# Two batches in the loop body of a graph-attention layer, and one batch written out behind the loop

## The chip, the cores and the metric

One core of a Trainium2 chip runs the whole program. The metric is the device time of one execution in microseconds; the time shown for a kernel is the median of its runs.

## The reference, cut to what matters

Two layers over x of 8 batches x 2048 rows x 256 features, float32, with one adjacency matrix of 2048 x 2048. Each layer's result is added to its input and normalised. Layer 0 is attention with four heads, whose softmax is taken anew in each of 8 segments of 256 keys:

```python
q = (x @ Wq.T + bq).reshape(B, N, H, Dh).transpose(0, 2, 1, 3)      # k and v likewise
scores = jnp.einsum('bhnd,bhjcd->bhnjc', q, kc) / jnp.sqrt(Dh)      # kc: k in 8 segments of 256
scores = jnp.where(mask == 0, -10.0, jnp.clip(scores, -10.0, 10.0))
attn = jax.nn.softmax(scores, axis=-1)                              # within a segment
ctx = jnp.einsum('bhnjc,bhjcd->bhnd', attn, vc)
out = layernorm(ctx @ Wo.T + bo + x) * gamma + beta
x = layernorm(x + out)
```

Layer 1 is a graph attention with a leaky ReLU and a softmax over all neighbours. It has a loop over pairs of batches of its own, which the change leaves as it is.

## The kernel before, in words

Layer 0 (`layer0`) is written once per engine, in one block, and the engines meet through semaphores alone. A batch is cut into four chunks c of 512 query rows (`NC` = 4), a chunk into 16 tiles of 128 keys (`JB`), taken two at a time as a segment: eight steps of two tiles in each chunk. For a tile, PE multiplies keys and queries into sc_ps (`scores`, L477), DVE clips and masks them into probs (L854), ACT takes the exponential (L378), POOL adds the two tiles of a segment (L275), PE forms the denominators (L484) and the context (L490), and DVE multiplies the context with the inverted denominator (`normalise`, L777): into ctx_t for the first segment of a chunk, into seg_ctx for the others, which POOL adds to ctx_t. The work on a segment ends two steps (`LAG`) behind its scores, so ctx_t is written in the third step of its chunk. The output projection, the residual and the two normalisations of a chunk lie in the following one or two chunks. The projections q, k and v of the following batch are placed among the scores by two tables, `uses` and `NEXT`; those of the following batch are issued from the end of a batch on, and `more` says whether there is one. A projection shares PE's array with the context products, in `pair_with` and `pair_with_two`; without one it is `pair_alone`.

The order in time on every engine is set by `run` (L100): a prologue, chunks 0 and 1 of batch 0 written out, a loop `Fori` (L104) with B - 1 = 7 iterations, and chunks 2 and 3 of the last batch with a tail. One iteration takes chunks 2 and 3 of batch i and chunks 0 and 1 of batch i + 1. So the loop turns between chunk 1 and chunk 2. The engines have a loop counter each; at the end of the body each one compares and branches for itself. A batch is named by a pair (i, s), loop counter and offset. What a wait counts up to is worked out by `count` from that pair: within the loop it is a value of the counter's register plus a number, outside it is a number. `batch_of` gives the part of a tensor in HBM that belongs to a batch. `following` and `back` give neighbouring batches, chunks and segments.

SP issues the loads and stores: in chunk 2 it reloads x_cols (2 MB, the transposed input of the following batch, L233) once PE has made the last q projection, and in every chunk it loads x_rows and stores a finished chunk.

The waits on PE: `scores` waits for s_read (DVE has read the bank), `sums_ready` for POOL's sums and ACT's logarithm, `contexts_ready` for DVE's and ACT's results, `other_rows_done` for matmuls of PE itself.

Of the kernel before, what the change touches and what calls it, by code (L numbers as in the profile page):

```python
# [35 lines left out]
def layer0(nc, x, xT, adjT, wqT, wkT, wvT, woT, bq, bk, bv, bo, gamma, beta, clip_hi, x1):  # L36
    B, N, F = x.shape
# [3 lines left out]
    JB = N // P  # L41
    NC = N // CW
    T = CW // P
# [3 lines left out]
    HALVES = DH // QUAD  # L47
    LIM = CLIP * DH ** 0.5
    SJ = SEG // P
# [3 lines left out]
    AHEAD = RING // SJ  # L53
    TO = T // 2
    VU = JB // 2
    assert SJ == 2 and NC == 4 and JB == 16 and B >= 2 and HALVES == 2 and T == 4


    uses = {0: ("v", 2), 1: ("k", 3, 0), 2: ("k", 3, 1), 3: ("q", 1, 0), 4: ("v", 3), 9: ("q", 1, 1), 10: ("v", 4),
# [13 lines left out]

    def count(b, per, n=0):
        i, s = b
        return i * per + (s * per + n)

    def batch_of(d, b):
        return d[b[0] + b[1]] if b[1] else d[b[0]]

    def following(b):
        return b[0], b[1] + 1
# [4 lines left out]
    def use_number(b, n, more):  # L87
        skipped = 0 if more else sum(other < n for other in NEXT)
        return count(b, PRJ, FIRST + order.index(n) - skipped)

    def second_number(b, n, more):
        skipped = 0 if more else sum(other < n for other in NEXT if other % 2)
        return count(b, len(SECOND), SECOND.index(n) - skipped)
# [6 lines left out]
    def run(engine, prologue, chunk, tail):  # L100
        prologue()
        for c in range(2):
            chunk((0, 0), c, c, True)
        with engine.Fori(0, B - 1) as i:  # L104
            for s, c in ((0, 2), (0, 3), (1, 0), (1, 1)):
                chunk((i, s), c, 2, True)
        for c in (2, 3):
            chunk((B - 1, 0), c, 2, False)
        tail((B - 1, 0))

    with ExitStack() as ctx:
        def sb(name, shape, dt=F32):
# [95 lines left out]
        def _(sp):  # L208
# [10 lines left out]
            def load_rows(b, c):  # L219
                sp.wait_ge(s_xfree, count(b, NC, c + 1))  # L220
                sp.dma_start(x_rows[:, c % 2, :, :], batch_of(x, b)[c * CW:(c + 1) * CW, :]
                             .rearrange("(t p) f -> p t f", p=P)).then_inc(s_x[c % 2], 16)

            def store_x1(b, c):
                sp.wait_ge(s_n[1], count(b, NC * T, (c + 1) * T))
                sp.sem_inc(s_stored, 1)
                sp.dma_start(batch_of(x1, b)[c * CW:(c + 1) * CW, :].rearrange("(t p) f -> p t f", p=P),
                             res[:, c % 2, :, :]).then_inc(s_x1[c % 2], 16)

            def chunk(b, c, prev, more):  # L230
                if c == 2 and more:
                    sp.wait_ge(s_prj, use_number(b, LAST_Q, more) + 1)
                    sp.dma_start(x_cols[:, :, :], batch_of(xT, following(b))  # L233
                                 .rearrange("(k p) n -> p k n", p=P)).then_inc(s_xT, 16)
                load_rows(b, c)
                if prev == 2:
                    store_x1(*back(b, c - 2, NC))

            def tail(b):
                store_x1(b, NC - 2)  # L240
                store_x1(b, NC - 1)
                for s in s_x1:
                    sp.wait_ge(s, 16 + 16 * B * NC // 2)

            run(sp, lambda: None, chunk, tail)

        @block.gpsimd
        def _(pool):
# [54 lines left out]
            def tail(b):  # L303
# [6 lines left out]
                inverse_deviation(b, NC - 1, 1)  # L310

            run(pool, lambda: None, chunk, tail)

        @block.scalar
        def _(act):
# [89 lines left out]
            def tail(b):  # L405
# [4 lines left out]
                for which in range(2):  # L410
                    for t in range(T):
                        norm(b, NC - 1, t, which)

            run(act, prologue, chunk, tail)

        @block.tensor
# [1174 lines left out]
def layers(nc, edges, x, xT, adjT, wqT, wkT, wvT, woT, bq, bk, bv, bo, gamma, beta, W, a, x1, out):  # L1591
    layer0(nc, x, xT, adjT, wqT, wkT, wvT, woT, bq, bk, bv, bo, gamma, beta, edges, x1)
    s_d = nc.dram_tensor("s_own", (1, x.shape[1]), F32, kind="Internal").ap()
    rows_d = nc.dram_tensor("rows", (2, 2, x.shape[1] // 2), F32, kind="Internal").ap()
    layer1(nc, x1, edges, W, a, s_d, rows_d, out)
# [25 lines left out]
```

## Time and profile before

| what | value |
|---|---|
| median of 3 runs | 3761.14 us (3759.18 to 3761.43) |
| profiled execution | 3766.52 us |
| its span | 3764.7 us |
| mean granted clock of PE | 0.983 |
| busy: PE, DVE, ACT, POOL | 94%, 82%, 68%, 57% of the span |
| instructions in the trace | 136320 |

The page is one execution, taken by the profiler. PE is the matmul engine TensorE, PEld its weight loads, DVE VectorE, ACT ScalarE, POOL GpSimd, SP SyncE; L12 is line 12 of the kernel. PEld also stands for PE's sequencer (PEldq), which issues weight loads, matmuls, waits, register operations and branches. In the 40 slices a digit is the busy share in tenths, and PEclk in a view of stretches is the granted clock as a share of 2.4 GHz. "Issue" is idle time for which the trace shows nothing that the engine waited for. Branches, waits and register operations do not count as busy time.

### The profile page before, as it was taken

The numbers are of one execution on the slowest core, as the hardware profiler recorded it, in microseconds if no ns is written. First come the engines' busy times: TensorE is split into PE (matmuls) and PEld (weight loads), VectorE is DVE, ScalarE is ACT, GpSimd is POOL, SyncE is SP. The second block draws the span as 40 slices with busy tenths as digits, with TensorE's granted clock in tenths as the row PEclk, the third lists the DMA queues.
The fourth block names the chain that finished last, engine by engine and source line by source line (L and its number), as shares of the span: only waits on it lengthen the run. The fifth ranks groups of instructions, "written<-read, shape, count | busy, mean of one in ns | idle before, by whom it ended". The sixth has DMA issues, their size and how long they took to land. (4 is left out here: it accounts for less than half of the span.)

```text
span 3764.7 us, 136320 instructions
## 1 busy us (share of the span) xinstructions
PE 3554.9 (94%) x57302; PEld 2472.4 (66%) x57302; DVE 3096.7 (82%) x3575; ACT 2547.5 (68%) x3746; POOL 2129.9 (57%) x1088
## 2 busy tenths in 40 slices
PE   5999999999999999999999999997499999999997
PEld 2656655655675575566567556553478888888886
DVE  6787788688688778868877886897599999999996
ACT  2666666666666666656666666664478889898897
POOL 1786778687677767767877776786012111112220
PEclk9999999999999999999999999998699999999999
DMA  6010010001001000100100100000212122222211
GB/s 228 3 36 14 20 37 14 17 17 42 14 14 37 20 14 16 41 14 14 42 14 14 42 14 14 20 19 19 73 47 67 58 70 67 69 68 68 57 34 57
DMA packets 128582, 145.63 MB, mean 39 GB/s; under 512 B 29776, under 2 KB 113616, under 8 KB 125904
## 3 DMA queue, kind: packets, MB, share of 16 engines
q1 hardware_dynamic: 126704, 136.14, 11.3%
q8 instruction: 481, 7.88, 0.9%
q14 instruction: 149, 1.22, 0.1%
q10 hardware_dynamic: 1248, 0.40, 0.1%
HBM read 102.70 MB, written 33.75 MB: 36 GB/s over the span
## 5 line engine op out<-in xcount | busy, mean ns | idle before, releaser
L275 POOL TENSOR_TENSOR psums<-probs 128x1024 f32<-128x1024 f32 x512 | 1288.4, 2517 | 631.8 <-ACT probs L378 630.2
L378 ACT ACTIVATE probs<-probs 128x1024 f32<-128x1024 f32 x1024 | 1083.7, 1058 | 818.3 <-DVE probs L854 796.9
L490 PE MATMUL ctx_ps<-probs,v_rows 64*32 64x512 f32 x16256 | 1479.5, 590 | 11.7 <-DVE seg_ctx L777 10.4
L854 DVE SCALAR_TENSOR_TENSOR probs<-sc_ps,edges 128x1024 f32<-128x1024 f32 x1024 | 1225.4, 1217 | 217.2 <-PE sc_ps L477 205.9
L477 PE MATMUL sc_ps<-q_cols,k_cols 64*32 64x512 f32 x16384 | 1207.0, 592 | 48.3 <-DVE probs L854 44.9
L1413 PE MATMUL out_ps<-wh,e 128*128 128x257 f32 x4096 | 926.0, 382 | 51.8 <-DVE e L1540 51.0
L1413 PEld LDWEIGHTS out_ps<-wh,e 128*128 128x128 f32 x4096 | 772.4, 190 | 170.9 <-issue 39.1
L490 PEld LDWEIGHTS ctx_ps<-probs,v_rows 64*32 64x32 f32 x16256 | 660.7, 106 | 291.8 <-issue 189.8
L477 PEld LDWEIGHTS sc_ps<-q_cols,k_cols 64*32 64x32 f32 x16384 | 531.0, 106 | 341.5 <-issue 217.2
L484 PE MATMUL den_ps<-psums,ones 64*32 64x512 f32 x4064 | 599.6, 594 | 18.0 <-DVE seg_ctx L777 11.2
L286 POOL TENSOR_TENSOR ctx_t<-ctx_t,seg_ctx 128x1024 f32<-128x1024 f32 x224 | 535.7, 2392 | 49.5 <-DVE seg_ctx L777 49.4
L1237 POOL TENSOR_TENSOR rstd<-var_eps,minus_half 128x4 f32<-128x4 f32 x32 | 110.3, 3446 | 688.6 <-DVE var_eps L1512 688.6
L777 DVE TENSOR_TENSOR seg_ctx<-ctx_ps,inv_den 128x1024 f32<-128x1024 f32 x224 | 274.0, 1223 | 252.8 <-PE ctx_ps L490 197.4
L1295 ACT ACTIVATE e_low<-low,s_fifth 128x512 f32<-128x512 f32 x512 | 363.4, 710 | 35.2 <-DMA low<-rows 30.1
L1298 ACT ACTIVATE e<-high,wh 128x512 f32<-128x512 f32 x512 | 363.2, 709 | 0.0
L1468 DVE SCALAR_TENSOR_TENSOR best<-edges,wh,best 128x1024 f32<-128x1024 int8 x240 | 329.0, 1375 | 3.9 <-ACT wh L1285 1.0
L1534 DVE TENSOR_TENSOR e<-e,e_low 128x1024 f32<-128x1024 f32 x256 | 311.5, 1217 | 17.7 <-ACT e L1298 13.8
L1540 DVE SCALAR_TENSOR_TENSOR e<-edges,e 128x1024 f32<-128x1024 int8 x256 | 311.5, 1217 | 0.0
L484 PEld LDWEIGHTS den_ps<-psums,ones 64*32 64x32 f32 x4064 | 187.5, 106 | 155.6 <-issue 142.2
L511 PE MATMUL prj_ps<-wo,ctx_t 64*32 64x256 f32 x3968 | 266.3, 376 | 0.0
L504 PE MATMUL prj_ps<-x_cols,wq 64*32 64x256 f32 x3840 | 261.7, 382 | 0.5 <-issue 0.5
L509 PE MATMUL prj_ps<-wv,x_cols 64*32 64x256 f32 x3904 | 260.4, 377 | 0.0
(96 smaller groups left out, 3216.4 us busy)
## 6 DMA issues: line engine op xcount, KB each, us to landing
x_cols<-in_xT SPq DMA_DIRECT2D x8, 2048.0 KB, 7.9
probs<-in_adjT SPq DMA_DIRECT2D x16, 1024.0 KB, 8.3
x_rows<-in_x SPq DMA_DIRECT2D x32, 512.0 KB, 4.1
x<-res SPq DMA_DIRECT2D x32, 512.0 KB, 2.9
x_in<-x SPq DMA_DIRECT2D x32, 512.0 KB, 4.8
x_res<-x SPq DMA_DIRECT2D x32, 512.0 KB, 5.8
out<-h SPq DMA_DIRECT2D x32, 512.0 KB, 3.3
high<-rows SPq DMA_DIRECT2D x16, 512.0 KB, 4.2
```

Of the source, the lines that this page charges most:

```text
L275: pool.tensor_tensor(psums[:, q % 2, pair, :], probs[:, (SJ * q) % RING, pair, :], probs[:, (SJ * q + 1) % RING, pair, :], ALU.add).then_i ...
L286: pool.tensor_tensor(ctx_t[:, c % 2, :, :], ctx_t[:, c % 2, :, :], seg_ctx[:, q % 2, :, :], ALU.add).then_inc(s_acc, 1)
L378: act.activation(probs[:, n % RING, pair, :], probs[:, n % RING, pair, :], ACT.Exp, scale=DH ** -0.5).then_inc(s_exp, 1)
L477: last = pe.matmul(sc_ps[quad(g), p, hh, :], k_cols[rows, p, at:at + QUAD], q_cols[rows, c % 2, p, :], start=True, stop=True)
L484: return pe.matmul(den_ps[quad(h), :], ones[head_rows(r), :], psums[head_rows(r), q % 2, h, :], start=(r == 0), stop=(r == 1))
L490: return pe.matmul(ctx_ps[quad(h), z, :], v_rows[head_rows(r), n % JB, at:at + QUAD], probs[head_rows(r), n % RING, h, :], start=start, st ...
L854: dve.scalar_tensor_tensor(out=probs[:, n % RING, pair, :], in0=sc_ps[:, p, :, :], scalar=-LIM, in1=clip_hi[:, j, c * CW:(c + 1) * CW][:, ...
L1295: act.activation(e_low[:, n % LRING, :], low[:, c * CW:(c + 1) * CW], ACT.Exp, bias=s_fifth[:, p, j:j + 1]).then_inc(s_lo, 1)
L1298: act.activation(e[:, n % ERING, :], high[:, c * CW:(c + 1) * CW], ACT.Exp, bias=wh[:, p, j, 1:2]).then_inc(s_hi, 1)
L1413: last = pe.matmul(out_ps[:, bank(c, t), 0:F + 1], e[:, n % ERING, t * P:(t + 1) * P], wh[:, p, j, 3:F + 4], start=(j == 0), stop=(j == JB ...
L1468: dve.scalar_tensor_tensor(out=own, in0=of, scalar=wh[:, p, j, 2:3], in1=own, op0=ALU.min, op1=ALU.max).then_inc(s_best[half], 1)
L1534: dve.tensor_tensor(tiles, tiles, e_low[:, n % LRING:n % LRING + 2, :], ALU.max).then_inc(s_max, 2)
```

## The change

`run` of layer 0 takes two batches in a loop body. The loop has B // 2 - 1 = 3 iterations of eight chunks: 2 and 3 of batch 2i, 0 and 1 of 2i + 1, then 2 and 3 of 2i + 1, 0 and 1 of 2i + 2. Behind it chunks 2 and 3 of batch 6 and 0 and 1 of batch 7 are written out, and behind these the last two chunks and the tail as before. `count` and `batch_of` take the counter as a number of pairs of batches. The same operations are issued in the same order on each engine. No other function is changed.

```diff
--- before.py
+++ after.py
@@ -53,7 +53,7 @@
     AHEAD = RING // SJ
     TO = T // 2
     VU = JB // 2
-    assert SJ == 2 and NC == 4 and JB == 16 and B >= 2 and HALVES == 2 and T == 4
+    assert SJ == 2 and NC == 4 and JB == 16 and B >= 4 and B % 2 == 0 and HALVES == 2 and T == 4
 
 
     uses = {0: ("v", 2), 1: ("k", 3, 0), 2: ("k", 3, 1), 3: ("q", 1, 0), 4: ("v", 3), 9: ("q", 1, 1), 10: ("v", 4),
@@ -73,10 +73,11 @@
 
     def count(b, per, n=0):
         i, s = b
-        return i * per + (s * per + n)
+        return i * (2 * per) + (s * per + n)
 
     def batch_of(d, b):
-        return d[b[0] + b[1]] if b[1] else d[b[0]]
+        i, s = b
+        return d.rearrange("(i s) n f -> i s n f", s=2)[i + s // 2, s % 2]
 
     def following(b):
         return b[0], b[1] + 1
@@ -101,12 +102,16 @@
         prologue()
         for c in range(2):
             chunk((0, 0), c, c, True)
-        with engine.Fori(0, B - 1) as i:
-            for s, c in ((0, 2), (0, 3), (1, 0), (1, 1)):
+        one = ((0, 2), (0, 3), (1, 0), (1, 1))
+        with engine.Fori(0, B // 2 - 1) as i:
+            for s, c in one + tuple((s + 1, c) for s, c in one):
                 chunk((i, s), c, 2, True)
+        i = B // 2 - 1
+        for s, c in one:
+            chunk((i, s), c, 2, True)
         for c in (2, 3):
-            chunk((B - 1, 0), c, 2, False)
-        tail((B - 1, 0))
+            chunk((i, 1), c, 2, False)
+        tail((i, 1))
 
     with ExitStack() as ctx:
         def sb(name, shape, dt=F32):
```

## Rows read from the trace of the kernel before

**Rows 1.** The page: busy time, share of the span and instructions of each engine

```profile
PE 3554.9 (94%) x57302; PEld 2472.4 (66%) x57302; DVE 3096.7 (82%) x3575; ACT 2547.5 (68%) x3746; POOL 2129.9 (57%) x1088
```

**Rows 2.** Busy time by stretch: a batch of layer 0 (length, busy, PEclk, DMA, GB/s)

```profile
221.30:542.30 321.00, 312.00 (x6681) 200.32 (x6667) 254.24 (x274) 201.79 (x248) 242.06 (x125) 1.00 0.07 23
```

**Rows 3.** Line L104, the loop of layer 0: duration ns min/median/max

```profile
L104 PEldq COMPARE_BRANCH  x7: 83/3406/3907, 522.4 to 2448.9; - x7
...
L104 DVEq COMPARE_BRANCH  x7: 55/63/63, 524.2 to 2450.7; - x7
```

**Rows 4.** Busy time by stretch, 10 us around four of the seven loop branches

```profile
521.00:531.00 10.00, 7.72 (x171) 4.22 (x163) 7.17 (x8) 5.73 (x7) 9.83 (x5) 1.00 0.03 8
840.40:850.40 10.00, 7.40 (x128) 4.07 (x114) 7.27 (x7) 5.73 (x7) 9.83 (x5) 0.83 0.03 8
1483.70:1493.70 10.00, 7.80 (x179) 4.25 (x167) 7.29 (x8) 5.74 (x7) 9.79 (x5) 1.00 0.03 8
2447.40:2457.40 10.00, 10.00 (x231) 6.18 (x223) 9.69 (x9) 5.83 (x8) 9.75 (x5) 1.00 0.01 2
```

**Rows 5.** Timeline of DVE: the ctx_t writes of chunks 1 and 2, each batch

```profile
161.01 1.23 DVE L777 TENSOR_TENSOR ctx_t<-ctx_ps,inv_den 128x1024 f32<-128x1024 f32 x1
...
234.63 1.23 DVE L777 TENSOR_TENSOR ctx_t<-ctx_ps,inv_den 128x1024 f32<-128x1024 f32 x1 [0.35 <-ACT inv_den L368]
...
479.50 1.23 DVE L777 TENSOR_TENSOR ctx_t<-ctx_ps,inv_den 128x1024 f32<-128x1024 f32 x1 [0.49 <-PE ctx_ps L490]
...
554.27 1.22 DVE L777 TENSOR_TENSOR ctx_t<-ctx_ps,inv_den 128x1024 f32<-128x1024 f32 x1 [0.35 <-ACT inv_den L368]
...
798.92 1.23 DVE L777 TENSOR_TENSOR ctx_t<-ctx_ps,inv_den 128x1024 f32<-128x1024 f32 x1 [0.49 <-PE ctx_ps L490]
...
875.69 1.22 DVE L777 TENSOR_TENSOR ctx_t<-ctx_ps,inv_den 128x1024 f32<-128x1024 f32 x1 [0.35 <-ACT inv_den L368]
...
1120.36 1.23 DVE L777 TENSOR_TENSOR ctx_t<-ctx_ps,inv_den 128x1024 f32<-128x1024 f32 x1 [0.49 <-PE ctx_ps L490]
...
1197.08 1.22 DVE L777 TENSOR_TENSOR ctx_t<-ctx_ps,inv_den 128x1024 f32<-128x1024 f32 x1 [0.34 <-ACT inv_den L368]
...
1442.21 1.23 DVE L777 TENSOR_TENSOR ctx_t<-ctx_ps,inv_den 128x1024 f32<-128x1024 f32 x1 [0.49 <-PE ctx_ps L490]
...
1516.94 1.22 DVE L777 TENSOR_TENSOR ctx_t<-ctx_ps,inv_den 128x1024 f32<-128x1024 f32 x1 [0.35 <-ACT inv_den L368]
...
1762.06 1.22 DVE L777 TENSOR_TENSOR ctx_t<-ctx_ps,inv_den 128x1024 f32<-128x1024 f32 x1 [0.49 <-PE ctx_ps L490]
...
1838.50 1.22 DVE L777 TENSOR_TENSOR ctx_t<-ctx_ps,inv_den 128x1024 f32<-128x1024 f32 x1 [0.34 <-ACT inv_den L368]
...
2083.43 1.23 DVE L777 TENSOR_TENSOR ctx_t<-ctx_ps,inv_den 128x1024 f32<-128x1024 f32 x1 [0.49 <-PE ctx_ps L490]
...
2160.08 1.22 DVE L777 TENSOR_TENSOR ctx_t<-ctx_ps,inv_den 128x1024 f32<-128x1024 f32 x1 [0.34 <-ACT inv_den L368]
...
2405.95 1.23 DVE L777 TENSOR_TENSOR ctx_t<-ctx_ps,inv_den 128x1024 f32<-128x1024 f32 x1 [0.49 <-PE ctx_ps L490]
...
2479.02 1.23 DVE L777 TENSOR_TENSOR ctx_t<-ctx_ps,inv_den 128x1024 f32<-128x1024 f32 x1
```

**Rows 6.** Waits of PE, 204 to 2600 us: total us, times, longest

```profile
PE sc_ps L477 <- issue: 2.8, 1, 2.8
...
PE prj_ps L504 <- issue: 0.5, 1, 0.5
```

**Rows 7.** Line L471 on PE's sequencer: duration ns min/median/max

```profile
L471 PEldq ALU_OP  x889: 32/32/32, 207.5 to 2448.0; - x178
```

**Rows 8.** The page: the larger DMA queue of instructions: packets, MB, share

```profile
q8 instruction: 481, 7.88, 0.9%
```

**Rows 9.** Line L1012, the loop of layer 1: duration ns min/median/max

```profile
L1012 PEldq COMPARE_BRANCH  x3: 76/3558/3594, 3012.8 to 3535.2; - x3
```

**Rows 10.** Busy time by stretch around the first jump of layer 1's loop

```profile
3005.00:3025.00 20.00, 20.00 (x98) 17.23 (x96) 18.05 (x22) 15.23 (x29) 4.21 (x2) 1.00 0.02 4
```

## The prediction

> **What bounds the kernel now.** I read the page first. The matmul engine PE is busy 94% of the 3764.7 us span [rows 1]. One batch of layer 0 takes 321.0 us, and in it PE is busy 312.0 us while DVE is busy 254, POOL 242 and ACT 202 [rows 2]. So PE sets the pace, and only time in which PE stands still or runs slowly can be won.
>
> The change concerns the end of a loop body, so the second view is the loop's own line, L104. Its compare-and-branch runs seven times on each engine. On DVE it takes 55 to 63 ns. On PE's sequencer it takes 83 ns at the least, 3406 at the median and 3907 at most [rows 3]. The loop runs its body seven times, so six of the seven branches jump back and one falls through; the fall-through is the 83 ns one, and the six jumps are the ones of 3.4 to 3.9 us. During them PE's sequencer issues nothing.
>
> The third view asks what reaches the array. In 10 us windows around the branch PE is busy 7.72, 7.40 and 7.80 us at three of the jumps, and all 10.00 us at the fall-through [rows 4]. The jumps come in two kinds: in the first and the fourth the granted clock stays 1.00; in the others (the second is shown) the window has 0.83, which is part of it at 1.2 GHz in place of 2.4 GHz, right after PE stood idle.
>
> The fourth view turns idle time into lost time, since part of a hole may be made good behind it. Each chunk writes ctx_t once by DVE's L777, two steps into the next stretch of PE's order, so the distance from chunk 1's write to chunk 2's holds exactly one boundary between chunks 1 and 2, the place where the loop turns. There are eight, one per batch [rows 5]:
> - batch 0, where the boundary is the entry into the loop, no jump: 234.63 - 161.01 = 73.62 us
> - batches 1 to 6, with a jump: 74.77, 76.77, 76.72, 74.73, 76.44, 76.65 us
> - batch 7, where the loop falls through: 2479.02 - 2405.95 = 73.07 us
>
> The six with a jump sum to 456.08 us, 76.01 in the mean. The two without a jump have a mean of 73.35. A jump therefore costs 76.01 - 73.35 = 2.67 us; the two kinds are about 74.75 (1.4 us lost, clock held) and 76.4 to 76.8 (3.1 to 3.4 us lost, clock fallen).
>
> **The change part by part.** After it the loop has three iterations of two batches, then a batch written out, then the two last chunks as before.
>
> Jumps: six become two, those behind batches 2 and 4. The four that go are worth 4 x 2.67 = 10.7 us. I take the mean and not the four values themselves (304.58 - 4 x 73.35 = 11.2), because which jump loses the clock need not stay with the batch. Bounds: with 73.62 as the level without a jump 4 x 2.39 = 9.6 us, with 73.07 4 x 2.94 = 11.8 us. The six jumps together lose 456.08 - 6 x 73.35 = 16.0 us. If the two that remain both hold the clock, they keep 2 x 1.4 = 2.8 us of it and 13.2 are saved; if both lose it, they keep 2 x 3.3 = 6.6 and 9.4 are saved.
>
> The same rows answer a rule that speaks against the change. The row has 3.4 us and more for a jump of this body. The Trainium skill, Advanced Engine Details and Errata, section Control Flow Timing, gives about 108 ns for a compare-and-branch; by that alone four jumps would be worth an estimated 0.4 us. The trace agrees with it for a branch that isn't taken (83 ns) and on DVE (63 ns). Of a taken branch the same skill says, in Runtime: NRT & Kernel Launch, section Instruction fetch mechanics, that a target outside the two resident pages has to be fetched by DMA first, and that is the side that PE's row takes.
>
> Branches on DVE, ACT, POOL and SP: four fewer of some 0.06 us each [rows 3]. DVE, the busiest of them, is idle for 321 - 254 = 67 us of each batch [rows 2], so this costs and brings nothing; SP issues loads a chunk ahead.
>
> Waits with constants: in the written-out batch the semaphore counts are numbers, not register sums. PE's sequencer runs 889 adds of 32 ns at the scores' wait (L471) in seven iterations, 127 or 4.1 us per batch [rows 7]. They lie beside the array's work as long as PE is busy, and PE is busy in 312 of 321 us. I take 0, between 0 and a gain of 4.1 us; nearest to it is chunk 2 of batch 7, which has constants and is 0.55 us shorter than batch 0's.
>
> Straight-line code: the second batch of the body and the written-out one are other addresses, so PE meets the ends of its fetched blocks elsewhere in the work. The fuller of the two instruction queues, q8, which I take for PE's, has 481 fetches for 57302 matmuls [rows 1, 8]; a batch has 6681 [rows 2], so some 56 fetches a batch. Over all of layer 0's steady stretch the waits put down to nothing but issue are one of 2.8 us before L477 (one of the jumps; the view puts the others down to DVE) and one of 0.5 us before L504 [rows 6]. So at most one late block in seven iterations, at 0.5 us. Four batches in new places: I take 0, between a gain of 0.5 us (it was in the old place) and a loss of 4 x 0.5 = 2 us.
>
> DMAs: the same transfers in the same order, with addresses from the pair's index. The 2 MB load of x_cols is still issued in chunk 2. SP's extra address operations delay nothing that PE waits for; its cost is 0, hidden by a whole chunk of lead.
>
> Layer 1: its loop also jumps back with 3558 and 3594 ns on PE's sequencer [rows 9], but in the 20 us window around one PE is busy 20.00 of 20 us [rows 10]. There the queue of issued matmuls covers the stall. The change shifts this loop's place in memory; whatever that does to its two jumps is covered, cost 0. It also says what the layer-0 jumps lack: cover. PE there waits on semaphores every few matmuls, so little is issued ahead.
>
> Sum: the profiled execution takes 3766.52 us (span 3764.7), less 10.7 gives 3755.8. The median of the three runs, 3761.14, is 5.4 us below the profiled execution; less 10.7 it gives **3750.4 us**, 0.28% faster. A measurement of this kernel can tell about 0.2%, 7.5 us, from no change.
>
> **The rivals.**
> A, the forecast: 3750.4 us.
>
> B, only the clock comes back. At the boundary POOL is busy 9.8 of 10 us, jump or not [rows 4], and both levels without a jump come from lighter places: batch 0 has no normalisation of an earlier chunk pair behind it, batch 7 no x_cols load. If at full load the boundary takes 74.75 us anyway, as it does at a jump that keeps its clock, then four boundaries save 4 x (76.01 - 74.75) = 5.0 us: 3756.1 us. Against it: batch 7's boundary has the whole POOL and DVE work and takes 73.07, and PE is busy all 10.00 us there.
>
> C, a jump itself costs no more than the 83 ns of the fall-through, and the 3.4 us are a wait that belongs to this point of the work and stays there. Then the gain is 4 x 0.083 = 0.3 us: 3760.8 us. Against it: the fall-through stands at the same point of the work, and its boundary takes 73.07 us. The Trainium skill's figure for compare-and-branch, named above, is the rule on this side.
>
> D, slower: late instruction blocks in the new copies. The four batches in new places have about 4 x 56 = 224 block ends. Each late one costs about the 0.5 us of L504's wait. The gain is used up when 21 of them, one in ten, are late. If one in five is late, 45 x 0.5 = 22 us are lost, 3773 us. For it: PE's sequencer has little lead in layer 0, as its jumps show, and one late block was seen. Against it: batch 7's chunk 2 is already at another place and has no such wait, and neither has any other block end of the seven iterations [rows 6].
>
> **How the numbers follow.** A 0.76, B 0.14, C 0.04, D 0.06. Around A the unknowns reach from 9.4 - 2 = 7.4 us saved to 13.2 + 4.1 = 17.3; the upper end needs both extremes and I cut it at 15, giving 3746. B is inside if the upper end is 3757, which leaves out C and D. The range is 3746 to 3757. Faster by over 0.2% means more than 7.5 us saved: A, 0.76 (its own lower end touches that bound). Within 0.2%: B and C, 0.18. Slower: D, 0.06.
>
> **What would show it.** In the profile after, PE's compare-and-branch at layer 0's loop line runs three times, twice at 3.4 us or more, once near 0.1. The distances between the ctx_t writes of chunks 1 and 2 are 73.0 to 73.7 in batches 0, 1, 3, 5, 6 and 7 and 74.7 to 76.8 in batches 2 and 4; in B the four freed ones are near 74.75. Elsewhere a batch keeps its length, and layer 1 its own. New waits for issue on PE inside chunks would show D. The forecast is wrong if the freed boundaries stay above 74.5, or if the second batch of the body is longer than the first by more than its missing jump explains.

## The result, and the profile after

The kernel after takes 3746.76 us (median of 6 runs, 3741.71 to 3750.36); the kernel before, beside it, 3761.01 us (6 runs, 3758.93 to 3762.54). The ratio is 0.996, 95% interval 0.995 to 0.997. 14.3 us are gone where 10.7 were forecast. The profiled executions lie further apart, 3766.52 us before and 3746.31 us after, because that of before was 5.5 us above its median and that of after was not above its own.

The page of after, its span and its busy line, beside [rows 1]:

```profile
span 3744.5 us, 135481 instructions
...
PE 3543.9 (95%) x57302; PEld 2475.5 (66%) x57302; DVE 3105.0 (83%) x3575; ACT 2547.3 (68%) x3746; POOL 2122.0 (57%) x1088
```

The span is 20.2 us shorter, and PE is busy 11 us less: some of what went was slow work and not idle time.

The loop line of after (L106), PE's sequencer and DVE, beside [rows 3]:

```profile
L106 PEldq COMPARE_BRANCH  x3: 83/3642/3702, 840.1 to 2117.7; - x3
...
L106 DVEq COMPARE_BRANCH  x3: 55/62/63, 841.8 to 2119.4; - x3
```

Three branches in place of seven: two jumps of 3.6 and 3.7 us and one of 83 ns that falls through. So four jumps of PE are gone.

Busy time of after in 10 us stretches, beside [rows 4]: a boundary between chunks 1 and 2 that was freed (batch 1), the two with a jump, and the fall-through (columns: length, busy and count of PE, PEld, DVE, ACT, POOL, then granted clock, DMA share, GB/s):

```profile
519.60:529.60 10.00, 10.00 (x224) 5.89 (x216) 9.61 (x8) 6.58 (x9) 9.81 (x5) 1.00 0.01 3
839.20:849.20 10.00, 7.49 (x168) 4.31 (x156) 7.59 (x6) 5.22 (x7) 9.59 (x4) 1.00 0.03 9
1478.00:1488.00 10.00, 7.43 (x171) 4.28 (x159) 7.53 (x6) 5.10 (x7) 9.49 (x4) 1.00 0.03 9
2116.30:2126.30 10.00, 10.00 (x229) 6.31 (x220) 9.73 (x8) 5.97 (x8) 9.79 (x5) 1.00 0.01 2
```

At the freed boundary PE is busy all 10.00 us, at the jumps 7.5. The clock stays at 1.00 at both jumps here.

The ctx_t writes of after in DVE's timeline, beside [rows 5]: chunks 1 and 2 of batch 1, chunks 1 and 2 of batch 2, chunks 1, 2 and 3 of batch 6, and all four chunks of batch 7:

```profile
479.35 1.23 DVE L782 TENSOR_TENSOR ctx_t<-ctx_ps,inv_den 128x1024 f32<-128x1024 f32 x1 [0.49 <-PE ctx_ps L495]
...
552.63 1.23 DVE L782 TENSOR_TENSOR ctx_t<-ctx_ps,inv_den 128x1024 f32<-128x1024 f32 x1 [0.34 <-ACT inv_den L373]
...
797.14 1.23 DVE L782 TENSOR_TENSOR ctx_t<-ctx_ps,inv_den 128x1024 f32<-128x1024 f32 x1 [0.49 <-PE ctx_ps L495]
...
873.08 1.22 DVE L782 TENSOR_TENSOR ctx_t<-ctx_ps,inv_den 128x1024 f32<-128x1024 f32 x1 [0.35 <-ACT inv_den L373]
...
2074.69 1.22 DVE L782 TENSOR_TENSOR ctx_t<-ctx_ps,inv_den 128x1024 f32<-128x1024 f32 x1 [0.49 <-PE ctx_ps L495]
...
2147.78 1.21 DVE L782 TENSOR_TENSOR ctx_t<-ctx_ps,inv_den 128x1024 f32<-128x1024 f32 x1
...
2220.80 1.23 DVE L782 TENSOR_TENSOR ctx_t<-ctx_ps,inv_den 128x1024 f32<-128x1024 f32 x1 [0.56 <-PE ctx_ps L495]
...
2311.09 1.23 DVE L782 TENSOR_TENSOR ctx_t<-ctx_ps,inv_den 128x1024 f32<-128x1024 f32 x1 [0.56 <-PE ctx_ps L495]
...
2389.47 1.21 DVE L782 TENSOR_TENSOR ctx_t<-ctx_ps,inv_den 128x1024 f32<-128x1024 f32 x1
...
2462.59 1.21 DVE L782 TENSOR_TENSOR ctx_t<-ctx_ps,inv_den 128x1024 f32<-128x1024 f32 x1
...
2530.05 1.23 DVE L782 TENSOR_TENSOR ctx_t<-ctx_ps,inv_den 128x1024 f32<-128x1024 f32 x1
```

Between chunk 1's and chunk 2's write lie 552.63 - 479.35 = 73.28 us in batch 1, and 73.32, 73.24 and 73.09 in batches 3, 5 and 6; together 292.93 where before had 304.58. **The four freed boundaries give back 11.65 us.** The two with a jump take 75.95 (rows above) and 75.98 us where before had 76.77 and 74.73: 0.4 more.

The rest is at the end of layer 0. The rows of before for chunk 3 of batch 6 and for chunks 0 and 3 of batch 7 (the others stand in [rows 5]):

```profile
2234.74 1.22 DVE L777 TENSOR_TENSOR ctx_t<-ctx_ps,inv_den 128x1024 f32<-128x1024 f32 x1 [0.56 <-PE ctx_ps L490]
...
2325.01 1.23 DVE L777 TENSOR_TENSOR ctx_t<-ctx_ps,inv_den 128x1024 f32<-128x1024 f32 x1 [0.49 <-PE ctx_ps L490]
...
2549.54 1.23 DVE L777 TENSOR_TENSOR ctx_t<-ctx_ps,inv_den 128x1024 f32<-128x1024 f32 x1 [0.71 <-PE ctx_ps L490]
```

Chunk 2 to 3 of batch 6 takes 73.02 in place of 2234.74 - 2160.08 = 74.66 us, chunk 0 to 1 of batch 7 78.38 in place of 2405.95 - 2325.01 = 80.94, chunk 2 to 3 of batch 7 67.46 in place of 2549.54 - 2479.02 = 70.52. These three give 1.64 + 2.56 + 3.06 = 7.3 us that the forecast does not have (0.5 of it is the wait at L504 of [rows 6], which lay there). The first two lie in the batch that is written out; the third does not, its code is the same in both kernels. The sizes of the second and the third vary from one execution to the next: the second profile of before (below) has 79.77 and 72.03 us there, 1.2 less and 1.5 more than the first.

What happens there is seen in the timeline around the first step of chunk 3, where DVE's times_gamma (res<-res,gamma_r) and POOL's addition to ctx_t begin at nearly the same time. Before, in batch 3 and in batch 7:

```profile
1244.36 2.38 POOL L286 TENSOR_TENSOR ctx_t<-ctx_t,seg_ctx 128x1024 f32<-128x1024 f32 x1
1244.58 2.71 DVE L817 TENSOR_TENSOR res<-res,gamma_r 128x512 f32<-128x512 f32 x1
...
2526.39 2.38 POOL L286 TENSOR_TENSOR ctx_t<-ctx_t,seg_ctx 128x1024 f32<-128x1024 f32 x1
2526.41 2.90 DVE L817 TENSOR_TENSOR res<-res,gamma_r 128x512 f32<-128x512 f32 x1
```

After, in batch 6 and in batch 7:

```profile
2195.10 0.68 DVE L822 TENSOR_TENSOR res<-res,gamma_r 128x512 f32<-128x512 f32 x1
2195.11 2.92 POOL L291 TENSOR_TENSOR ctx_t<-ctx_t,seg_ctx 128x1024 f32<-128x1024 f32 x1
...
2509.82 0.68 DVE L822 TENSOR_TENSOR res<-res,gamma_r 128x512 f32<-128x512 f32 x1
2509.83 2.93 POOL L291 TENSOR_TENSOR ctx_t<-ctx_t,seg_ctx 128x1024 f32<-128x1024 f32 x1
```

When POOL begins first, by 0.22 or by 0.02 us, DVE's operation takes 2.71 or 2.90 us. When DVE begins first, by 0.01 us, it takes 0.68, and it is POOL's that grows, from 2.38 to 2.92. DVE's later operations come behind it, among them the clip and the normalising, for which PE waits. In batch 3 DVE's operation ends at 1244.58 + 2.71 = 1247.29 us, 0.55 behind POOL's end at 1246.74, and in batch 6 POOL's ends at 2198.03, 2.25 behind DVE's end at 2195.78. So the second one has nearly its whole usual length left when the first ends: one of the two holds something that both need, for its whole length. The Trainium skill, SBUF — State Buffer, section SBUF: two separate sides, says just this of Vector instructions with two SBUF inputs and GpSimd: they share a pair of ports, whichever starts first keeps it for the whole instruction, and the other blocks. The rows agree.

### The profile page after: what moved, and what is told of

Its sections match the earlier page's. It is cut to its first block and busy times, and to the rows that moved or that the text cites. A ratio compares the mean times of both kernels' runs of the same rounds, so it can differ in the third digit from the quotient of the medians.

```text
span 3744.5 us, 135481 instructions
## 1 busy us (share of the span) xinstructions
PE 3543.9 (95%) x57302; PEld 2475.5 (66%) x57302; DVE 3105.0 (83%) x3575; ACT 2547.3 (68%) x3746; POOL 2122.0 (57%) x1088
## 5 line engine op out<-in xcount | busy, mean ns | idle before, releaser
L489 PE MATMUL den_ps<-psums,ones 64*32 64x512 f32 x4064 | 596.8, 591 | 17.3 <-DVE seg_ctx L782 10.5
L1539 DVE TENSOR_TENSOR e<-e,e_low 128x1024 f32<-128x1024 f32 x256 | 318.6, 1245 | 18.5 <-ACT e L1303 14.3
```

The source lines that it names most:

```text
L489: return pe.matmul(den_ps[quad(h), :], ones[head_rows(r), :], psums[head_rows(r), q % 2, h, :], start=(r == 0), stop=(r == 1))
L1539: dve.tensor_tensor(tiles, tiles, e_low[:, n % LRING:n % LRING + 2, :], ALU.max).then_inc(s_max, 2)
```

## The experiments

Every edit is in layer 0; layer 1 is left alone. Theory 1: four jumps, and beside them the order in which DVE and POOL come to that shared thing. Rivals: jumps alone, each dearer; the place of the code; PE's own register adds.

**The kernel before, profiled again.** No edit.

> The kernel before, profiled a second time, to see how many of its six jumps lose the clock. In the first profile four did, and that execution took 3766.5 us where the other runs took 3759 to 3762.5. If a lost clock costs some 1.9 us (76.65 - 74.75), the ordinary runs have one to three jumps fewer that lose it: I expect two or three in this profile and a time near 3761 to 3763. Rival: the number stays at four and the profiled execution was long for another reason. Against itself the time is the same within 0.1%.

3759.08 us (ratio 1.000, 0.999 to 1.0009); the profiled execution took 3764.28 us, again well above the median, and again four of the six jumps lost the clock (boundaries of 76.3 to 76.5 us; the other two 74.9 and 75.4). So the expectation missed: the number stayed at four, as the rival had it. How many lose it in an ordinary execution the records do not show, and with that part of the distance between profiled and median times stays open. In this trace the last chunk of batch 7 has the near tie once more, fallen the other way by start and not by length:

```profile
2524.39 2.94 DVE L817 TENSOR_TENSOR res<-res,gamma_r 128x512 f32<-128x512 f32 x1
2524.41 2.37 POOL L286 TENSOR_TENSOR ctx_t<-ctx_t,seg_ctx 128x1024 f32<-128x1024 f32 x1
```

At 0.02 us apart the recorded start does not tell who wins; the length does.

**The written-out batch as a loop of one iteration.**

```diff
-        i = B // 2 - 1
-        for s, c in one:
-            chunk((i, s), c, 2, True)
+        with engine.Fori(B // 2 - 1, B // 2) as i:
+            for s, c in one:
+                chunk((i, s), c, 2, True)
+        i = B // 2 - 1
```

> The kernel after, but the batch written out behind the loop is put into a loop of one iteration: no jump more than after (its branch falls through), the same order, but every wait count of that batch is again a register sum. Theory 1 (the gain beyond the jumps comes from the constants: DVE's or POOL's instructions start some tens of ns earlier or later and the order in which the two take turns flips): batch 6's chunk 3 and batch 7's chunks 0 and 1 lose their 4 us and perhaps the 2.9 us of batch 7's last chunk too; time 3751 to 3754. Rival (the gain comes from the place of the code or from the state that the jump-free boundaries leave behind): the time stays at 3746 to 3748.

3745.45 us, ratio 0.9961 (0.9947 to 0.9974). It doesn't tell the theories apart, since the edit did not do what it was for: the trace has a branch at the loop's end (67 ns, not taken) but no register sums in that batch, one POOL register operation in chunks 0 and 1 of batch 7 where before has 52. The counter of a single iteration had become a number. It stands as a second measurement of the kernel after.

**Six iterations and one batch written out.**

```diff
-        with engine.Fori(0, B - 1) as i:
-            for s, c in ((0, 2), (0, 3), (1, 0), (1, 1)):
+        one = ((0, 2), (0, 3), (1, 0), (1, 1))
+        with engine.Fori(0, B - 2) as i:
+            for s, c in one:
                 chunk((i, s), c, 2, True)
+        for s, c in one:
+            chunk((B - 2, s), c, 2, True)
```

> The kernel before with a loop of six iterations of one batch, and the last batch written out with constants: five jumps in place of six. Theory 1 (constants flip the order of DVE and POOL): one jump less, 1.8 to 2.7 us, plus some 7 us as in the written-out batch and last chunk of after: 3751 to 3753. Rival (all of the gain is jumps, each dearer than I had it): one jump less alone, 3757.5 to 3759.

3758.63 us (11 runs, 3751.38 to 3761.17), ratio 0.9995, 0.9986 to 1.0004: within the error no gain. The time lies in the rival's range, and the 9 us less of theory 1 are outside the interval. The profile says otherwise: layer 1's first matmul begins at 2632.8 in place of the 2641.9 us of the second profile of before, so what lies ahead of it is 9.1 us shorter, and in the written-out batch chunks 2 and 3 are short (71.8 and 86.1 us where a batch with registers has 73.7 and 87.4), chunk 1 of batch 7 is not. But from that matmul to the end it takes 4.0 us more (1124.6 for 1120.6), and the profile shows half of the reason: layer 1's jump found no full cover (the stretch around its first jump, and its branch):

```profile
2997.00:3017.00 20.00, 18.42 (x89) 15.82 (x88) 18.04 (x22) 14.87 (x28) 3.75 (x1) 1.00 0.12 27
```

```profile
L1015 PEldq COMPARE_BRANCH  x3: 79/4852/5097, 3002.5 to 3527.0; - x3
```

With stalls of 4.9 and 5.1 us in place of 3.6 [rows 9] PE is busy 18.42 of 20 us where it was 20.00 [rows 10]; the chunks behind the two jumps are 1.2 and 0.9 us longer. The other half was not traced, and neither was the distance from the 5 us between the profiles to the 1 us between the medians. So this kernel supports theory 1 by its written-out batch and not by its time.

**All of layer 0 written out.** The loop becomes a `for` over range(B - 1).

> Layer 0 without a loop: no jump, and constants in every batch. Theory 1: against after two jumps less (2 x 2.3 = 4.6 us) and six more batches with the 4 us of the written-out one (24 us): 3716 to 3722. Rival, jumps alone: 3741 to 3743. If the place of the code decides whether the constants help, the batches differ among each other and the time lies between.

3716.30 us, ratio 0.9881 (0.9866 to 0.9897), as theory 1 had it. Every boundary between chunks 1 and 2 takes 71.1 to 71.7 us. Taken from clip to clip, chunks 2 and 3 take 71.8 to 72.3 and 86.0 to 86.3 us, where the loop of before has 73.1 to 74.6 and 87.4. At the first step of chunk 3 DVE's operation takes 0.68 us in all eight batches.

**Written out on PE alone; on all but POOL; on all but DVE.** `run` takes the `for` in place of the loop on PE alone, as below; in the two other kernels the condition is `engine is not nc.gpsimd` and `engine is not nc.vector`:

```diff
-        with engine.Fori(0, B - 1) as i:
-            for s, c in ((0, 2), (0, 3), (1, 0), (1, 1)):
-                chunk((i, s), c, 2, True)
+        if engine is nc.tensor:
+            for i in range(B - 1):
+                for s, c in ((0, 2), (0, 3), (1, 0), (1, 1)):
+                    chunk((i, s), c, 2, True)
+        else:
+            with engine.Fori(0, B - 1) as i:
+                for s, c in ((0, 2), (0, 3), (1, 0), (1, 1)):
+                    chunk((i, s), c, 2, True)
```

> The kernel before, but PE alone has layer 0 written out: PE has no jump and constants in its waits; DVE, ACT, POOL and SP keep the loop of one batch with register sums. Theory 1 (beyond the jumps the gain comes from the order in which POOL's ctx_t addition and DVE's SBUF operations take turns, which POOL's or DVE's register sums shift): only the six jumps go, 6 x 2.5 = 15 us: 3744 to 3748, and chunks 1, 2 and 3 keep their 74.2, 73.3 and 87.4 us. Rival (PE's own register sums are what costs 1.4 us a chunk, or DVE, ACT and POOL do not matter): as with everything written out, 3716 to 3722.

3751.80 us, ratio 0.9972 (0.996 to 0.9983): 11 us less, not 15, and outside the ranges of both theories. In the profile the boundaries of batches 1 to 6 take 73.6 to 73.8 us in place of 74.7 to 76.8, PE's clock stays at its upper level from 100 to 2500 us, and chunks 3 keep their 87.4 us. So six jumps gone and PE's register sums gone give that and no more; PE's own sums, which my forecast bounded at 4.1 us a batch, are worth nothing here. Part of the missing 4 us went into layer 1 (1124.0 us from its first matmul to the end, before 1121.8). The profiled executions differ by 15.1 us, or 12.8 by the second one of before, so the rest belongs to the open distance between profiles and medians.

> Everything in layer 0 written out except on POOL, which keeps the loop of one batch with register sums. Theory 1, POOL's half: in registers POOL's ctx_t addition starts some 50 ns ahead of DVE's times_gamma and add_x, and DVE's operation then takes 2.9 us in place of 0.7; so the 1.4 us a chunk are lost again: 3738 to 3748. Rival (DVE's sums decide): POOL's registers change nothing, 3715 to 3722.

> Everything in layer 0 written out except on DVE, which keeps the loop of one batch with register sums. Theory 1, POOL's half: POOL with constants starts later and DVE's short operation still comes first: 3715 to 3724. Rival (DVE's own sums delay its operation behind POOL's): 3738 to 3748.

3740.74 us (ratio 0.994, 0.9923 to 0.9957) and 3740.40 us (0.9936, 0.992 to 0.9953): by the ratios each loses 21 to 22 of the 45 us that writing everything out had brought. My theory named POOL's sums alone, and in that half it was wrong: either engine's sums bring the loss back. The timelines at the first step of chunk 3 of batch 3, POOL in the loop:

```profile
1231.38 2.38 POOL L291 TENSOR_TENSOR ctx_t<-ctx_t,seg_ctx 128x1024 f32<-128x1024 f32 x1
1231.44 2.87 DVE L822 TENSOR_TENSOR res<-res,gamma_r 128x512 f32<-128x512 f32 x1
```

DVE in the loop:

```profile
1234.38 2.40 POOL L291 TENSOR_TENSOR ctx_t<-ctx_t,seg_ctx 128x1024 f32<-128x1024 f32 x1
1234.54 2.79 DVE L822 TENSOR_TENSOR res<-res,gamma_r 128x512 f32<-128x512 f32 x1
```

POOL begins 0.06 us ahead when it alone has registers, 0.16 when DVE alone has, 0.22 with both (the first pair of rows of before, above), and within 0.05 of it when neither has. What counts is the distance of the two starts, and both engines' sums move it. They are not all that moves it: in the loop of after, where both have registers, batch 3 lies behind a freed boundary and has 0.07, with POOL still first.

```profile
1238.36 2.39 POOL L291 TENSOR_TENSOR ctx_t<-ctx_t,seg_ctx 128x1024 f32<-128x1024 f32 x1
1238.43 2.86 DVE L822 TENSOR_TENSOR res<-res,gamma_r 128x512 f32<-128x512 f32 x1
```

**A fulfilled wait on POOL ahead of the addition.**

```diff
+                pool.wait_ge(s_ones, 4)
                 pool.tensor_tensor(ctx_t[:, c % 2, :, :], ctx_t[:, c % 2, :, :], seg_ctx[:, q % 2, :, :],
```

> The kernel after with one wait more on POOL, already fulfilled, right ahead of every addition to ctx_t (some 50 ns of POOL's sequencer). If a start of POOL some 50 ns later is all that the constants do, DVE's operation comes first in the batches of the loop too: up to 6 batches x 4.2 us, 3721 to 3735. Rival (the order is set by something else, or the sequencer's 50 ns are hidden since it runs ahead of POOL): no change against after, 3743 to 3750.

3747.95 us, ratio 0.9959 (0.9945 to 0.9973): no change against after, as the rival had it. POOL's addition begins no later in the loop's batches: its sequencer comes to the extra wait while POOL is still at work on the sum before. So a later start of POOL was not put to the test here.

**The order made certain.** POOL's addition waits for DVE's operation in the first two steps of a chunk:

```diff
-            def add_segment(b, q):
+            def add_segment(b, q, behind=None):
...
+                if behind:
+                    pool.wait_ge(*behind)
...
-                        add_segment(*back(b, q - LAG - 1, SEGS))
+                        old, oc = back(b, c - 2, NC)
+                        behind = prev == 2 and {0: (s_gam, count(old, 2 * NC, 2 * oc + 2)),
+                                                1: (s_z, count(old, 2 * NC, 2 * oc + 2))}.get(k)
+                        add_segment(*back(b, q - LAG - 1, SEGS), behind)
```

> The kernel after with two more waits on POOL in a chunk, both real ones: its addition to ctx_t in a chunk's first step waits until DVE has done times_gamma, that in the second step until DVE has done add_x. So DVE's short operation is always first. Theory (the order at these two places is worth 1.4 us a chunk, whoever has registers): chunks 1, 2 and 3 of batches 1 to 6 become as short as with everything written out: 18 chunks x 1.4 us less those that were short already, 3722 to 3730. Rival (POOL's later start costs as much as DVE gains, since POOL is busy 9.8 of 10 us at a chunk's start): 3743 to 3755.

> The kernel before with the same two waits on POOL and nothing else: six jumps and registers in every batch. Theory: 20 to 26 us less than before, 3735 to 3741. Rival: within 5 us of before.

> Everything in layer 0 written out, with the same two waits on POOL. There DVE is first in most chunks already, in the first or in the second step but not in both. Theory: the second step gains too, up to 1 us a chunk: 3700 to 3716. Rival: no more to gain, 3712 to 3720.

> The kernel after, once more, beside the runs below. 3743 to 3750 us. In the profile the four freed boundaries stay freed; the chunks of the written-out batch are each either short or long by some 1.4 us, and not the same ones as in the first profile if the order of DVE and POOL there is a near tie (starts within 20 ns of each other). Rival: the same chunks are short every time.

| kernel | us | ratio to before (95%) |
|---|---|---|
| after, once more, on this chip | 3751.94 | 0.9975 (0.9964 to 0.9987) |
| after, DVE first | 3718.97 | 0.9883 (0.9867 to 0.990) |
| before, DVE first | 3735.29 | 0.9925 (0.9909 to 0.9942) |
| all written out, DVE first | 3711.07 | 0.986 (0.9843 to 0.9876) |

The theory held in the two kernels with a loop; after came out 3 us below its range of 3722 to 3730. All written out does not decide: its 3711.07 lies within the theory's range and 1 us below the rival's, and its interval overlaps the 0.9866 to 0.9897 of the kernel without the waits. After with DVE first, at the same place as the rows before:

```profile
1224.38 0.68 DVE L827 TENSOR_TENSOR res<-res,gamma_r 128x512 f32<-128x512 f32 x1
1225.14 2.39 POOL L293 TENSOR_TENSOR ctx_t<-ctx_t,seg_ctx 128x1024 f32<-128x1024 f32 x1 [0.78 <-DVE res L827]
```

POOL begins at 0.76 us behind DVE; DVE's operation takes 0.68, POOL's its usual 2.39. Over the whole execution the two DVE lines of before (gamma and the addition of x), and then those of before with DVE first:

```profile
L824 DVE TENSOR_TENSOR res<-res,x_rows 128x512 f32<-128x512 f32 x64 | 118.2, 1848 | 0.0
L817 DVE TENSOR_TENSOR res<-res,gamma_r 128x512 f32<-128x512 f32 x64 | 99.0, 1546 | 3.3 <-ACT res L359 3.3
```

```profile
L829 DVE TENSOR_TENSOR res<-res,x_rows 128x512 f32<-128x512 f32 x64 | 83.8, 1311 | 0.0
L822 DVE TENSOR_TENSOR res<-res,gamma_r 128x512 f32<-128x512 f32 x64 | 57.2, 894 | 3.3 <-ACT res L364 3.3
```

1546 ns become 894, and 1848 become 1311. How this reaches PE is seen in its waits between 204 and 2560 us (total us, times, longest), before and then before with DVE first:

```profile
PE sc_ps L477 <- DVE probs L854: 29.5, 21, 2.6
PE den_ps L484 <- DVE seg_ctx L777: 11.2, 8, 1.9
PE ctx_ps L490 <- DVE seg_ctx L777: 10.4, 14, 0.8
```

```profile
PE sc_ps L482 <- DVE probs L859: 39.5, 29, 2.6
```

The 21.6 us of waiting for DVE's normalising (seg_ctx) are gone altogether; 10 us of it come back as waits for the clip. Two waits in the kernel before bring 26 us, more than the change under study. How the part beyond PE's waits comes about was not traced.

With the order fixed the jumps can be read with less noise. The ctx_t writes of chunks 1 and 2 of before with DVE first, in batch 0 (no jump) and batch 1 (jump), and the stretch around that jump:

```profile
160.95 1.22 DVE L782 TENSOR_TENSOR ctx_t<-ctx_ps,inv_den 128x1024 f32<-128x1024 f32 x1 [0.56 <-PE ctx_ps L495]
...
233.61 1.21 DVE L782 TENSOR_TENSOR ctx_t<-ctx_ps,inv_den 128x1024 f32<-128x1024 f32 x1
...
474.75 1.21 DVE L782 TENSOR_TENSOR ctx_t<-ctx_ps,inv_den 128x1024 f32<-128x1024 f32 x1
...
551.17 1.21 DVE L782 TENSOR_TENSOR ctx_t<-ctx_ps,inv_den 128x1024 f32<-128x1024 f32 x1
```

```profile
516.00:526.00 10.00, 7.75 (x136) 4.19 (x127) 6.29 (x7) 5.74 (x7) 6.58 (x4) 0.83 0.02 7
```

72.66 us without, 76.42 with; the other five are 76.3 to 76.9, all with a fallen clock (0.83 in the stretch). After with DVE first has 72.2 to 72.4 at its freed boundaries, and 75.5 and 76.7 at its two jumps. The medians differ by 3735.29 - 3718.97 = 16.3 us for four jumps, 4.1 each. That is the price in this kernel, not in before, where the same four jumps cost 2.9 each.

The kernel after, profiled again, gained less here (9.4 us, where its first measurement had 14.3 and the one-iteration loop 14.2; its 3751.94 is 2 us above the expected range), and the tie at the last chunk of batch 7, which had fallen to DVE, fell to POOL:

```profile
2510.24 2.38 POOL L291 TENSOR_TENSOR ctx_t<-ctx_t,seg_ctx 128x1024 f32<-128x1024 f32 x1
2510.25 2.92 DVE L822 TENSOR_TENSOR res<-res,gamma_r 128x512 f32<-128x512 f32 x1
```

while chunk 2 of batch 6, long in the first profile (73.2 us), was short (72.0). The same chunks are not short every time: a near tie, as expected.

## Why the prediction was right or wrong

**The bound, and what a jump costs: right in the mean.** PE sets the pace of layer 0, and its jump is what the loop loses by. The four freed boundaries gave 11.65 us where the sum had 10.7 (11.2 with the values of just those batches), and all four lie in the predicted 73.0 to 73.7. With PE alone written out the boundaries came free too, so rivals B (74.75 stays anyway) and C (the stall belongs to the place) are refuted: the freed boundaries are 73.1 to 73.3.

The split by the clock was not right. The two jumps that stayed are within the predicted 74.7 to 76.8, at 75.95 and 75.98, but both kept the clock, and for that kind the prediction had 74.75, 1.4 us lost and not 2.7. A fallen clock therefore does not account for all of the 1.9 us between the two kinds; after with DVE first, where one jump kept it and one lost it, has 75.5 and 76.7, 1.2 apart. DVE's times_gamma behind the first jump of before and behind the first of after, both with the clock held:

```profile
528.71 0.83 DVE L817 TENSOR_TENSOR res<-res,gamma_r 128x512 f32<-128x512 f32 x1
...
846.56 2.93 DVE L822 TENSOR_TENSOR res<-res,gamma_r 128x512 f32<-128x512 f32 x1
```

In the seven profiles in which a jump kept the clock with the order left to chance, a boundary of 74.7 to 75.4 us goes with 0.7 to 0.9 us for this operation, and one of 75.9 to 76.0 with 2.7 to 2.9. So the order of DVE and POOL is likely to be in the price of a jump too; no run changes it at a jump alone.

One comparison in the prediction was loose: 83 and 63 ns were said to agree with a cited figure of about 108 ns. They lie below it, and the rows decide; the sum uses neither.

**Late instruction blocks: right.** Rival D did not come. PE's waits between 204 and 2560 us name issue nowhere in after, and the 0.5 us at L504 are gone. They are gone in the second profile of before as well, so the change need not be the reason.

**Waits with constants: the step that failed.** I set them at 0, between 0 and 4.1 us, and thought of PE's 32 ns adds. The written-out batch gave 4.2 us in the first profile (0.5 of them the late block), and with everything written out it is some 4.6 us in nearly every batch: 78.4, 71.6 and 73.1 us from chunk 0's ctx_t write to chunk 3's, where a batch of after's loop without a jump has 79.8, 73.3 and 74.6. That the bound of 4.1 lies near this is luck, as it was worked out from the adds of the wrong engine. The gain does not come from PE's adds, which are worth nothing (written out on PE alone), but from those of DVE and POOL, which shift their two starts and so decide which of them comes first at the start of a chunk. With constants on both they begin within 0.05 us of each other, so DVE comes first in some chunks and not in others; with registers on either POOL nearly always does. The 3.1 us in the last chunk of batch 7 are not due to the change: that chunk has constants in both kernels, and its tie fell to POOL twice in before (70.5 and 72.0 us), and in after once to DVE (67.5) and once to POOL (69.9). None of [rows 1 to 10] shows this: I had read DVE as idle for 67 us of a batch and so as without a price, though one of its operations took 0.7 us in one place and 2.9 in another.

**Median and profiled execution.** I carried the profile's sum over to the median one to one. The profiles differ by 20.2 us (11.65 - 0.4 + 7.3, and some 1.7 in small pieces), the medians by 14.3. Both profiles of before lay 5 us above its median. That the ordinary executions of before lose the clock at fewer jumps would explain it; it was not shown, and before with DVE first, which lost it at all six, has its profiled execution at its median. The 20.2 us lie beyond even the 17.3 at which the prediction's unknowns end, so that the median lies within 3746 to 3757 is in part luck. And a second measurement of the same change gave 9.4 us, with the forecast of 10.7 between the two: the medians alone do not show the miss, the chunks do.

**Layer 1: right for after, too wide as put.** After's layer 1 took 1120.8 us from its first matmul on, before's 1121.8 and 1120.6. But "whatever that does to its two jumps is covered" does not hold: in after PE is busy 19.56 of the 20 us around the first of them, and in six and one, at stalls of 4.9 to 5.1 us the cover ran out by about 1 us a jump.

## What to carry to other kernels

A branch that takes 83 ns when it falls through stopped PE's sequencer for 3.4 us or more when it jumped, while DVE's took 62 or 63 ns then; price it by the distance between two fixed operations across the turn, with and without a jump, not by the branch's own row or by the idle time alone. When a change only takes instructions off sequencers, look for places where two engines begin operations on the same thing within some tens of ns: the spread of one operation's length (0.68 to 2.9 us here) shows them. In this kernel the order was better fixed by a wait than left to chance; it brought 26 us in the kernel before.

## What the runs showed of the hardware that was not expected

- DVE's times_gamma, with two SBUF inputs, takes 0.68 us when it begins first and 2.7 to 2.9 us if POOL's addition began 0.02 to 0.22 us ahead of it; if DVE begins first, POOL's takes 2.92 in place of 2.38.
- The stall of a jump on PE depends on the program: 3.4 to 3.9 us in most, 4.4 to 5.2 in layer 1 of six and one and of the kernels in which PE's layer 0 is all written out (3.4 in layer 1 of after, which has a batch written out too).
- After a jump the clock fell to its lower level for 3.4 us in four of six cases in both profiles of before, in all six of before with DVE first, in none of two in the first profile of after and one of two in its second.
- A loop of one iteration left no register sums, only the branch.
